# Four moves in the order of a mixer step: factors, table load, expert search, convolution copies

## The edit

Four instructions' places move; what is computed stays as it is. TensorE turns the factors of the next step behind batch 1, turns the normalised rows behind batch 2, and computes the logits inside batch 3, ahead of its second half. VectorE copies the factors behind batch 1's sum and the logits behind batch 3's, and searches the top experts one slot later (a copy of the search is added behind the last slot). ScalarE does the first two heads' exponentials at the start of their own slot, behind the convolution copies, instead of at the end of the slot before; and the load of silu's table stands between the two copies of k.

```diff
@@ TensorE
-            def attend(st, b):
+            def attend(st, b, between=None):
...
                 if b == 0:
                     wait(pe_, sd_ready, NH, st, NH)
+                if between is not None:
+                    between()
                 own(1).then_inc(heads_out, 1)
...
                 attend(st, 0)
+                attend(st, 1)
                 if not is_last(st):
                     turn_factors(nx)
-                attend(st, 1)
+                attend(st, 2)
                 if pp.exists:
                     turn_xn(pp, None if is_last(st) else nx)
-                attend(st, 2)
-                if pp.exists:
-                    route(pp)
-                attend(st, 3)
+                attend(st, 3, lambda: route(pp) if pp.exists else None)
@@ VectorE
                 weigh_k(st)
+                if ppp.exists:
+                    find_top(ppp)
                 if pp.exists:
                     normalise_rows(pp)
...
                 sum_heads(st, 0)
-                if not is_last(st):
-                    keep_factors(nx)
                 if ppp.exists:
                     place_tokens(ppp)
                     probabilities(ppp)
                 sum_heads(st, 1)
+                if not is_last(st):
+                    keep_factors(nx)
                 if pv.exists:
                     row_moments(pv)
                 sum_heads(st, 2)
+                sum_heads(st, 3)
                 if pp.exists:
                     keep_logits(pp)
-                    find_top(pp)
-                sum_heads(st, 3)
                 normalise(st)
...
             add_residual(LAST)
+            find_top(LAST.prev.prev)
             choose(LAST.prev.prev)
@@ ScalarE
-            def keep_k(st):
-                for m in range(KT):
-                    wait(act, qk_proj, 2 * KT, st, KT + m + 1)
-                    A.activation(kT[:, m, :], SC[2 + m][:, :], ACT.Copy).then_inc(k_kept, 1)
+            def keep_k(st, m):
+                wait(act, qk_proj, 2 * KT, st, KT + m + 1)
+                A.activation(kT[:, m, :], SC[2 + m][:, :], ACT.Copy).then_inc(k_kept, 1)
...
                     begin_conv(nx)
+                exp_weights(st, range(0, EARLY))
                 keep_q(st)
-                keep_k(st)
+                keep_k(st, 0)
                 if not is_last(st):
                     A.preload_act_table_set("silu_and_others")
+                keep_k(st, 1)
+                if not is_last(st):
                     silu_x(nx)
                     A.preload_act_table_set("natural_log_exp_and_others")
...
                     keep_xn(pp)
-                if not is_last(st):
-                    exp_weights(nx, range(0, EARLY))
...
             exp_rows(first)
-            exp_weights(first, range(0, EARLY))
             steps(slot, act)
```

## What the kernel has to compute

```python
h = pe[x]                                            # (8, 2048, 128)
# mixer: x_up = layernorm(h) @ W_up.T, split in x_mlstm and x_og
x_mlstm = silu(causal_conv4(x_mlstm) + conv_b)
q, k, v = x_mlstm @ Wq.T, x_mlstm @ Wk.T, x_mlstm @ Wv.T
vecI, vecF = log(sigmoid(i_pre) + eps), log(sigmoid(f_pre) + eps)
# per chunk of the sequence, with B = cumsum(vecF):
Dmat = exp(logD - m_comb)                            # decay, masked below the diagonal
num  = (q k^T * scale * Dmat) v + (q * factor) C     # own chunk + carried state C
C    = decay * C + (k * factor)^T v                  # state update
h1   = h + ((num / den + skip * x_mlstm) * silu(x_og)) @ W_down.T
# experts: top 2 of 8 by layernorm(h1) @ Wr.T + br
out  = h1 + sum over top 2 of prob * (gelu(xn @ W1[e] + b1[e]) @ W2[e] + b2[e])
```

## Baseline

| what | value |
|---|---|
| median of 3 runs | 1951.14 us (1945.39 to 1951.54) |
| the profiled execution | 1944.68 us, its span 1942.8 us |
| PE busy | 1515.1 us, 78% |
| DVE busy | 1313.3 us, 68% |
| POOL busy | 939.9 us, 48% |
| ACT busy | 835.2 us, 43% |
| mean granted TensorE clock | 0.897 |

### Profiler output for the unedited kernel

One profiled execution on the slowest core, in us unless ns is written; L12 is line 12 of the kernel. 1 busy time (PEld: TensorE's weight loads), 2 busy tenths in 40 slices (PEclk: granted clock), 3 DMA queues, 4 the chain that ended last, 5 costly groups with the idle time before them and its releaser, 6 DMA issues. The chain is left out here.

```text
span 1942.8 us, 34207 instructions
## 1 busy us (share of the span) xinstructions
PE 1515.1 (78%) x10371; PEld 1207.1 (62%) x10371; DVE 1313.3 (68%) x4076; ACT 835.2 (43%) x2062; POOL 939.9 (48%) x945
## 2 busy tenths in 40 slices
PE   2498989889988989899888888888379998885000
PEld 1377767777777767777677776777357775663000
DVE  4277888888878888888888888887633334444222
ACT  1354455544555455544555445552035554442000
POOL 1322355445554555545655455554500007776776
PEclk8698999999999999999999999998579999998555
DMA  3523223232233323332233322332234345774333
GB/s 89 165 81 109 89 96 112 99 131 88 98 108 102 131 94 104 109 125 94 98 110 99 131 89 94 100 110 84 64 121 131 133 140 184 214 214 153 96 105 88
DMA packets 128077, 222.65 MB, mean 115 GB/s; under 512 B 20895, under 2 KB 84677, under 8 KB 123845
## 3 DMA queue, kind: packets, MB, share of 16 engines
q1 hardware_dynamic: 85509, 123.93, 18.4%
q0 software_dynamic: 30912, 76.07, 13.8%
q10 hardware_dynamic: 11520, 20.98, 2.8%
HBM read 160.29 MB, written 60.61 MB: 114 GB/s over the span
## 5 line engine op out<-in xcount | busy, mean ns | idle before, releaser
L1422 ACT ACTIVATE decay<-decay,cols 128x128 f32<-128x128 f32 x1024 | 311.5, 387 | 244.0 <-POOL decay L1583 244.0
L1638 POOL DMA_INDIRECT expert_rows<-slot_out,slot_idx x256 | 244.9, 956 | 279.1 <-issue 278.1
L1583 POOL TENSOR_SCALAR_AFFINE_SELECT decay<-decay 128x2048 f32<-128x2048 f32 x64 | 126.8, 2001 | 463.9 <-DMA decay<-stab_dram 463.9
L722 PE MATMUL bank<-v,decay 128*128 128x132 f32 x2048 | 304.1, 296 | 14.6 <-DVE decay L986 14.6
L1595 POOL DMA_INDIRECT slot_in<-xn,slot_i x256 | 266.5, 1041 | 99.5 <-issue 74.2
L722 PEld LDWEIGHTS bank<-v,decay 128*128 128x128 f32 x2048 | 275.2, 206 | 20.2 <-DVE decay L986 17.8
L986 DVE TENSOR_TENSOR decay<-bank,decay 128x512 f32<-128x512 f32 x256 | 164.5, 684 | 40.9 <-ACT decay L1422 22.4
L860 PE MATMUL bank<-tile_xT,w_now 128*128 128x512 f32 x320 | 163.1, 635 | 27.5 <-DVE tile_xT L1274 26.9
L670 PE MATMUL bank<-wvg,xm 128*128 128x272 f32 x512 | 135.0, 408 | 51.7 <-ACT xm L1396 41.2
L868 PE MATMUL bank<-w_now,hidden 128*128 128x128 f32 x1280 | 156.0, 275 | 0.0
L1558 POOL DMA_INDIRECT x_rows<-table_x,x_idx x132 | 126.1, 955 | 56.6 <-issue 55.0
(11 more groups left out here) (186 smaller groups left out, 2687.1 us busy)
## 6 DMA issues: line engine op xcount, KB each, us to landing
decay<-stab_dram SPq DMA_DIRECT2D x32, 2048.0 KB, 7.6
tile_rows<-slot_in SPq DMA_DIRECT2D x80, 256.0 KB, 2.7
slot_out<-tile_out ACTq DMA_DIRECT2D x80, 256.0 KB
h<-h_sb SPq DMA_DIRECT2D x32, 256.0 KB
h_again<-h SPq DMA_DIRECT2D x32, 256.0 KB
out<-out_rows SPq DMA_DIRECT2D x32, 256.0 KB, 2.8
slot_in<-xn,slot_i POOLq DMA_INDIRECT x256, 2.2
expert_rows<-slot_out,slot_idx POOLq DMA_INDIRECT x256
```

What stands on the lines that cost most here:

```text
L722: last = T.matmul(o[:, k * HPK * E1:(k + 1) * HPK * E1], decay[st.g][:, b * NH + k * HPK + r, 0:L], v1[st.g][:, b, k, r, :, :].rearrange(" ...
L1422: last = A.activation(e, e, ACT.Exp, bias=cols[st.g][:, 0, b * NH + h:b * NH + h + 1])
L1638: Q.indirect_dma_start(out=expert_rows[st.g][:, j, :], out_offset=None, in_=slot_out[0:rows, :], in_offset=bass.IndirectOffsetOnAxis(ap=sl ...
```

## Forecast, written ahead of the run

The prediction took the broadcast, mask and scatter ring, 40 us, to bound middle steps. Early steps -9 us, last step about 2 gained, drain about 2 lost, stated sum -8: 1943 us, range 1929 to 1956.

## Timing with the edit

The edit saved 1.4% of the run time.

The changed kernel takes 1918.92 us in the median of 4 runs (1915.7 to 1924.66), against 1948.27 us for the kernel before on the same chips: ratio 0.9857, 95% interval 0.9819 to 0.9895. The profiled spans are 1913.6 and 1942.8 us, 29.2 us apart. The forecast was 1943 us, with a range down to 1929.

What follows compares the result with a forecast made beforehand.

Steps and rivals of the forecast that it cites:

- The ring through the scatter: Mixer loop, row_stab through broadcast, mask, scatters and xn to next row_stab: closes at 40 us, unchanged; middle steps gain nothing.
- the search's 1.7 us in the sum: VectorE's expert search, 837.40 to 839.09, leaves the tail; one of the reliefs that alone could give steps of about 37.5 us.
- Steps ahead of the first scatter wait: Four or five early mixer steps, 39.6 us each, gain about 2 us each: -9 us.
- The last step and the drain: Last step, with no mask to wait for, gains about 2 us; search in the drain before choose costs about 2.
- the terms -9, -2 and +2 us: Early steps -9 us, last step about 2 more gained, search in the drain about 2 lost; stated sum -8 us.
- the way to slower: Idle before second value projection, about 2.5 us, drops TensorE's clock: 0.5 us in 26 steps, about 1958 us; slower, chance 0.16.
- The five steps put at 39.6 us: Mixer steps ahead of the first binding scatter, four or five at 39.6 us each, to gain about 2 us each.
- What all moves could give without the scatter: Mixer loop: closing the TensorE, VectorE and ScalarE waits and moving the search could alone bring a step to about 37.5 us.

## Review

### Why the prediction was wrong

A ring here is a chain of waits that leads from one step's row_stab to the next one's. The prediction said: a middle step is closed by one ring (row_stab, broadcast, mask, eight scatters, their landing, xn, second value projection, row_stab), the change does not touch it, so 26 middle steps gain nothing and only the first steps do; 1943 us. The kernel took 1918.92 us.

**The main cause of the outcome is the factors' new place on TensorE, behind batch 1.** With the factors alone put back between batches 0 and 1, and the other moves kept, the kernel took 1941.24 us against 1947.42 for the kernel before: three quarters of the gain are gone. With TensorE's new order and VectorE's copies that follow it alone, it took 1924.89 us, 22.5 us of the full change's 29.4; that run also puts batch 3's sum ahead of the expert search, so its gain is not the factors' alone. The search moved alone gave nothing (1956.32 us against 1953.50).

**The ring through the scatter was real and was rightly said to stay.** Its length is the sum of its parts: row_stab to mask, 5.2 us to the first scatter, the scatters, at least 1.38 us to xn, and 13.00 us to the next row_stab. With the mean stretches this makes 39.28 us before (9.25 + 5.20 + 10.45 + 1.38 + 13.00) and 39.27 after (9.03 + 5.19 + 10.67 + 1.38 + 13.00): the broadcast became 0.22 us shorter, the scatters 0.22 us longer.

**The step that failed: that this ring set every middle step.** A step took 40.17 us on average, 0.9 us more than that ring. I had read one step, in which the scatter's wait was 1.54 us, and a count of 24 waits; in eight of these the wait was 0.2 to 0.3 us, and in 12 of 26 steps the stretch from xn to row_stab was 14.1 to 14.5 us instead of 13.0, because TensorE reached the second value projection later than the gates were ready. With four buffers for the normalised rows, which takes the scatter out of the ring, the order of before still needed 39.91 us a step, and the changed order 38.57. Two rings of nearly the same length were closed, and each step took the longer. The change shortened the second: steps fell to 39.44 us, 0.2 us above the scatter's ring. Of the 19.0 us that the middle lost, 14.8 are in the stretch from xn to row_stab. They come from those 12 steps: eight in which the search held q (about 9 us above 13.00 in sum) and four in which the clock had fallen (about 6).

**What made TensorE's ring long in four of the twelve steps: its clock.** Ahead of the factors TensorE waited 0.98 us for scores and then 1.62 us for the factors, and behind that its granted clock was 0.50 of full, 1.2 GHz, for 3.4 or 6.8 us in some steps, in the rest of the attention. In the five kernels with the factors between batches 0 and 1, the clock fell there in 43 of 130 middle steps; in the three with the factors behind batch 1 in none of 78; and in two with the old order and the gap filled with idle transposes in none of 52. All 43 falls stand beside a second wait of 1.61 or 1.62 us; not every such wait had one, but where TensorE came late and the wait was shorter or absent there was none. Filling the gap took the kernel with the search moved alone from a ratio of 1.0017 to 0.9953, and the kernel before to 0.9976. So the clock's falls there are worth about 5 us in the order of before (1947.46 us against 1952.55, and the interval reaches down to nearly nothing), and about 12 (the difference of the two ratios, 0.0064 of 1953 us) where the search has been moved: with 14 falls in 26 steps, the search alone gained nothing. The clock is a part of the 29.4 us and not most of it. The steps of before without a fall took 39.99 us on average, 0.55 more than those of the changed kernel, and those with one 40.91. The Trainium skill, on the page "TensorE: Matmul & The Clock Gate", section "HAM oscillation — how this bites in real kernels", describes an engine that falls back to half rate at each recurring pause and starts the next work slow. The trace agrees in kind: eight matmuls of the attention took 2.13 us behind the gap and 1.06 us later in the same tail.

**In the other eight: the search behind the mask.** In the order of before, the search's last operation on VectorE took 0.17 us in a step without a mask beside it, and up to 1.95 us when GpSimd's mask ran; it ended together with one of the two mask instructions (at 720.55, the mask at 720.50). The sum of batch 3 and q stood behind it, so without a fall of the clock q started 3.0 us behind the mask's start (14 steps) or, where the broadcast came early, 4.97 us behind it (eight). In the changed kernel the same operation takes 0.17 to 0.19 us in every step. The mask now meets an operation behind batch 3's sum, the first of den, which takes up to 1.78 us instead of 0.20, but q no longer stands behind it. The Trainium skill, "Advanced Engine Details and Errata", section "GPSIMD Details", says that the Pool engine shares a read and a write interface with DVE, and that this conflicts with DVE instructions with two SBUF inputs; this operation has two, and the trace agrees. The prediction had the search's 1.7 us in the sum as time of its own and missed that it tied TensorE to the broadcast.

**The rest of the prediction, point by point.**
- Steps ahead of the first scatter wait: forecast -9 us, measured -8.4 (194.47 to 186.04 us from row_stab 0 to 5). Here the other moves count: the factors moved alone left this stretch at 192.40.
- The last step and the drain: forecast 0 in sum, measured -0.7.
- Two sums were off by little: the terms -9, -2 and +2 us make -9 and not -8, and the way to slower, 0.5 us in each of 26 steps on top of 1943 us, makes 1956 and not 1958. The five steps put at 39.6 us took 36.5 to 39.8.
- What all moves could give without the scatter: forecast steps of 37.5 us, measured 38.57 with four buffers. In its trace the moved search stands between VectorE's skip connection and xn with no wait around it; that this is the reason was not tested.
- The way to slower: idle time did gather ahead of the second value projection (1.72 us in one step), but the clock did not fall more often. In the middle it fell 18 times before and 13 times after. I named the right mechanism and looked at the wrong gap: the one that mattered was there before, and the change closed it.

**The broadcast, and what stays open.** The first mask began 9.25 us behind row_stab before and 9.03 after, which is 5.6 of the 19.0 us, and the factors' place goes with it: 9.02 and 9.03 us in the two kernels with the factors behind batch 1 and two buffers, 9.28 with four, 9.25 to 9.56 in the seven others. The landing does not follow how long before row_stab the gathers end, and filling the gap did not shorten it. What it does follow is on record in the DMA queues. In some steps a packet of 16 KB on a queue that the profile calls "instruction" (q8) runs during the broadcast. Two broadcasts of the kernel before, one with such a packet (the window 1190.8 to 1199.9 us) and one without (670.5 to 677.1), each by its DMA queues (packets, MB, share of 16 engines) and its issue (last number: us to landing):

```profile
q1 hardware_dynamic: 144, 2.10, 59.6%
q8 instruction: 1, 0.02, 0.9%
decay<-stab_dram SPq DMA_DIRECT2D x1, 2048.0 KB, 9.1
...
q1 hardware_dynamic: 144, 2.10, 76.9%
decay<-stab_dram SPq DMA_DIRECT2D x1, 2048.0 KB, 6.7
```

Over the 260 middle steps of all ten kernels, the broadcast took 8.17 us from issue to landing where such a packet started 0.5 to 6 us behind its issue (96 steps, never under 7.5), and 7.23 us where none did (164 steps). In the kernel before there were 11 such steps (8.05 us, the others 7.13), in the changed kernel 6 (8.06, the others 7.02); five steps fewer at about 1 us each are about 5 us. So the order of TensorE's work seems to reach the broadcast by way of when instructions are loaded. That is read from the traces and not tested: no run moved these loads alone. Open too are why the eight scatters took 0.22 us longer after the change, and how exactly the gain divides between the clock, the search's release and the broadcast. The convolution's part was not run alone.

### What to carry to other kernels

A wait in one step shows which of several rings came last there, not how far behind the others were: take the step's length and the stretch behind the wait over all steps, and compare the sum of the ring with the mean step, before saying that relief elsewhere gains nothing. On a nearly full TensorE, a recurring gap can cost more than the gap itself, through the clock: with the search moved alone, q came 14.79 us after row_stab in the steps with a fall, 12.20 in the others, and 12.44 on average once the gap was filled. Moving ready work into it, or even idle work, can pay, and a move that shortens another engine's tail may show nothing until the gap is closed. Parts of a reordering need not add up: here the search alone gave nothing, one part gave three quarters, and together they stopped at the next ring.

### What the runs showed of the hardware

- In 43 of 130 steps TensorE's clock fell to 0.50 around a wait of 0.98 us and one of 1.62 us with 1.17 us of matmuls between them, and stayed there for 3.4 or 6.8 us although the engine was busy from the end of the gap. Twelve transposes, 1.47 us in sum, in the second wait were enough to prevent it in 52 of 52 steps.
- A VectorE operation of 0.17 us with two SBUF inputs (below_top) took up to 1.95 us, until GpSimd's running mask instruction of 2.0 us ended. The same befell a tensor_scalar with one SBUF input (ln_var, 0.17 us elsewhere, up to 1.91 in the kernel before). Operations next to them that read PSUM were not held (osum took 0.43 us beside the mask as elsewhere), nor was the search's MAX8, which reads SBUF (0.15 us).
- In the kernel before, the mask that waits for the same broadcast of 2048 KB began 8.3 to 10.8 us behind row_stab. From issue to landing the broadcast took 8.05 us in the 11 middle steps with an instruction packet of 16 KB early in it, and 7.13 us in the other 15.
